# Two graph layers on eight cores: epsilon inside the statistics, w1's low half on VectorE, 13 warm-ups, new orders

**Profile.** The page is one execution under the profiler, slowest core; times in us unless marked ns, Lnnn a source line. Parts: engine busy times, 40 slices in busy tenths (PEclk is TensorE's granted clock), DMA queues, the critical chain, the costliest instruction groups (busy, mean ns, idle before and its releaser), DMA issues.

```text
span 57.8 us, 1130 instructions; the slowest of 8 cores (57.2 to 57.8 us)
## 1 busy us (share of the span) xinstructions
PE 53.7 (93%) x398; PEld 48.3 (84%) x398; DVE 41.3 (71%) x122; ACT 33.1 (57%) x70; POOL 27.7 (48%) x33
## 2 busy tenths in 40 slices
PE   1999999999999999999999999999999999999900
PEld 0333398989999999899999999999999999898800
DVE  1069325979946286986679879999999989816930
ACT  5300957169477954714569667595689997433000
POOL 4004526850048899799739997993004000062000
PEclk9999999999999999999999999999999999999999
DMA  0597979993200000000000000000000000001582
GB/s 0 186 277 105 252 238 338 342 305 148 91 0 0 0 0 0 0 6 0 0 0 0 11 0 6 0 0 0 0 0 0 0 11 0 0 0 75 224 334 93
DMA packets 2885, 4.40 MB, mean 76 GB/s; under 512 B 320, under 2 KB 1216, under 8 KB 2880
## 3 DMA queue, kind: packets, MB, share of 16 engines
q1 hardware_dynamic: 2880, 4.33, 24.8%
HBM read 3.28 MB, written 1.05 MB: 75 GB/s over the span
## 4 chain that ended last, share of the span: by engine, by line
PE 93%; DVE 1%; issue 1%
PE psum L522 62%; PE psum L534 11%; PE psum L600 6%; PE psum L553 6%; PE psum L631 3%; PE psum L542 3%; PE psum L675 1%; DVE x_pair L486 1%; DVE zeros L380 0%; PE psum L669 0%
## 5 line engine op out<-in xcount | busy, mean ns | idle before, releaser
L270 POOL TENSOR_TENSOR rstd<-ve,minus_half 128x2 f32<-128x2 f32 x8 | 6.1, 758 | 12.2 <-DVE ve L406 12.1
L304 ACT ACTIVATE h<-x_pair,shift,rstd 128x256 f32<-128x256 f32 x16 | 8.6, 594 | 5.1 <-DVE shift L411 5.1
L396 DVE BATCH_NORM_STATS2 stats<-x_pair 128x6 f32<-128x256 f32 x16 | 6.0, 417 | 2.4 <-DMA x_pair<-in_x 2.3
L534 PE MATMUL psum<-zeros 128*128 128x512 bf16 x16 | 6.5, 598 | 1.2 <-DVE zeros L380 1.2
L534 PEld LDWEIGHTS psum<-zeros 128*128 128x128 bf16 x16 | 2.2, 143 | 5.0 <-issue 3.9
L286 POOL TENSOR_TENSOR feat_lo<-feat,feat_hi 128x512 fp32r<-128x512 f32 x4 | 5.6, 1393 | 1.0 <-DVE feat_hi L432 0.9
L277 POOL TENSOR_TENSOR x_pair<-x_pair,b_all 128x512 f32<-128x512 f32 x4 | 5.9, 1480 | 0.0
L522 PE MATMUL psum<-w_hi,feat_hi 128*128 128x256 f32 x32 | 5.5, 293 | 0.1
L265 POOL TENSOR_TENSOR w_lo<-w_raw,w_hi 128x512 fp32r<-128x512 f32 x3 | 3.9, 1287 | 3.1 <-DVE w_hi L384 3.1
L522 PE MATMUL psum<-w_hi,feat_lo 128*128 128x256 f32 x32 | 5.1, 283 | 0.0
L320 ACT ACTIVATE feat<-psum,first 128x256 f32<-128x256 f32 x8 | 3.4, 471 | 3.1 <-PE psum L522 3.1
(11 more groups left out here) (81 smaller groups left out, 146.2 us busy)
## 6 DMA issues: line engine op xcount, KB each, us to landing
x_pair<-in_x SPq DMA_DIRECT2D x4, 256.0 KB, 4.7
w_raw<-in_w SPq DMA_DIRECT2D x3, 256.0 KB, 6.3
out<-x_pair SPq DMA_DIRECT2D x3, 256.0 KB, 2.2
qk<-in_qkT SPq DMA_DIRECT2D x2, 256.0 KB, 8.3
aT<-in_adjT SPq DMA_DIRECT2D x3, 128.0 KB, 6.2
wv_raw<-in_wv SPq DMA_DIRECT2D x1, 256.0 KB, 7.8
out<-x_pair SPq DMA_DIRECT2D x2, 128.0 KB, 2.1
first<-in_first SPq DMA_DIRECT2D x1, 134.0 KB, 4.7
```

The costliest lines, as they stand in the source:

```text
L270: pool.tensor_tensor(rstd[p][:], ve[p][:], minus_half[:], ALU.pow).then_inc(rstd_made[layer], 1)
L304: nc.scalar.activation(dst[p][:, g], x_pair[p][:, g], ACT.Relu, bias=shift[p][:, g:g + 1], scale=rstd[p][:, g:g + 1]).then_inc(made, 1)
L396: last = nc.vector.bn_stats(stats[p][:, g, :], x_pair[p][:, g, :])
L534: nc.tensor.matmul(psum[:, BANKS - 1, :], zeros[:, 0:P], zeros[:], start=True, stop=True)
```

**Starting point.**

| what | value |
| --- | --- |
| time, median of 3 runs | 60.07 us (59.4 to 60.7) |
| the profiled execution's own time | 59.65 us |
| its span on the slowest core | 57.8 us (cores: 57.2 to 57.8) |
| TensorE busy | 53.7 us, 93% of the span |
| VectorE busy | 41.3 us, 71% |
| ScalarE busy | 33.1 us, 57% |
| GpSimd busy | 27.7 us, 48% |
| share of TensorE in the chain that ended last | 93% |
| granted TensorE clock, mean of cores | 0.996 to 1.00 |

**Reference program.**

```python
h = jnp.maximum(_layernorm(x, axis=-1), 0.0)          # (x - m) / sqrt(v + 1e-5)
h = relu(adj @ (h @ W1) + b1)
h = relu(adj @ (h @ W2) + b2)
x = x + adj @ (h @ W3) + b3
h = jnp.maximum(_layernorm(x, axis=-1), 0.0)
q, k = jnp.split(h @ Wqk, 2, axis=-1)
v = h @ Wv
agg = adj @ (k * mask[:, :, None])
w = inv_scale * mask * einsum('bid,bid->bi', q, agg)
x = x + softmax(w, axis=1)[:, :, None] * v
```

**Modification.** The statistics of a row get a third tuple, whose count and mean are zero and whose third entry is epsilon times 256, so that the aggregation of the tuples gives the variance with epsilon in it; the separate addition (`ve`) is gone. VectorE writes those constants at the start. The low half of w1 is subtracted on VectorE instead of GpSimd. w1 is loaded ahead of the second adjacency. There are 13 warm-ups instead of 16, and the steps of all engines stand in a new order, with new PSUM banks.

```diff
--- before.py
+++ after.py
@@ -35,30 +35,30 @@
 
 STORE_ORDER = (0, 1, 2)
 SP_ORDER = """
-x:0 x:1 first:0 adj:1 weight:w1 weight:w2 x:2 adj:2 weight:w3 x:3 adj:3 qk:0 qk:1 b3:0 weight:wv
+x:0 x:1 first:0 weight:w1 adj:1 weight:w2 x:2 adj:2 weight:w3 x:3 adj:3 qk:0 qk:1 b3:0 weight:wv
 """
 PE_ORDER = """
-warm:16 zT:0/0 zT:1/1 o1:0/2 o1:1/3 s2:0/4 s2:1/5 zT:2/6 o2:0/7 o1:2/0 o2:1/1 zT:3/2 s3:0/3 s2:2/4 m:0/5 o2:2/6 x1:0/7
-o1:3/0 s3:1/1 m:1 s2:3/3 x1:1/4 s3:2/2 h2T:0/6 o2:3/7 x1:2/0 t:0/1 s3:3/5 h2T:1/3 agg:0/4 x1:3/2 agg:1/7 v:0/6 v:1/0
-h2T:2/5 t:1/4 t:2/2 h2T:3/3 agg:2/7 turn_w:0/1 agg:3/5 t:3/4 turn_p:0/7 v:2/1 v:3/3 turn_w:1/5 v:4/2 v:5/7 turn_p:1/6
-v:6/4 v:7/0
+warm:13 zT:0/0 zT:1/1 o1:0/2 o1:1/3 s2:0/4 s2:1/5 o2:0/6 zT:2/7 o2:1/0 o1:2/1 m:0/2 s3:0/3 s2:2/4 zT:3/5 x1:0/6 s3:1/7
+o1:3/0 m:1 o2:2/1 x1:1/3 s2:3/4 s3:2/5 h2T:0/6 o2:3/7 x1:2/0 t:0/1 s3:3/3 h2T:1/2 agg:0/4 x1:3/5 v:0/6 v:1/7 h2T:2/0
+agg:1/3 t:1/4 t:2/5 h2T:3/2 turn_w:0/1 agg:2/3 agg:3/0 t:3/4 turn_p:0/3 v:2/2 v:3/1 turn_w:1/0 v:4/5 v:5/3 turn_p:1/6
+v:6/4 v:7/7
 """
 ACT_ORDER = """
-h:0 h:1 zT_hi:0 zT_hi:1 o1:0 o1:1 h:2 s2:0 s2:1 zT_hi:2 o2:0 h:3 o1:2 o2:1 s3_hi:0 zT_hi:3 s2:2 o2:2 o1:3 s3_hi:1 h2:0
-m_hi:0 h2m_hi:0 s2:3 s3_hi:2 h2T_hi:0 o2:3 h2:1 h2m_hi:1 s3_hi:3 agg:0 h2T_hi:1 h2:2 agg:1 h2T_hi:2 h2m_hi:2 h2:3
+h:0 h:1 zT_hi:0 zT_hi:1 o1:0 o1:1 s2:0 h:2 s2:1 o2:0 zT_hi:2 o2:1 o1:2 h:3 s3_hi:0 zT_hi:3 s2:2 s3_hi:1 o1:3 o2:2 h2:0
+m_hi:0 h2m_hi:0 s2:3 s3_hi:2 h2T_hi:0 o2:3 h2:1 h2m_hi:1 s3_hi:3 h2T_hi:1 agg:0 h2:2 h2T_hi:2 h2m_hi:2 agg:1 h2:3
 h2m_hi:3 h2T_hi:3 agg:2 exp:0 agg:3 p_col:0 scale_v:0 exp:1 p_col:1
 """
 DVE_ORDER = """
-stats1:0 aggr1:0 stats1:1 aggr1:1 shift1:0 aT_hi:0 shift1:1 w_hi:w1 zT_lo:0 w_hi:w2 zT_lo:1 stats1:2 aggr1:2 o1_hi:0
-o1_lo:0 shift1:2 aT_hi:1 o1_hi:1 o1_lo:1 aT_hi:2 stats1:3 aggr1:3 shift1:3 w_hi:w3 zT_lo:2 o2_hi:0 o1_hi:2 o1_lo:2
-s3_lo:0 w_hi:wv zT_lo:3 o2_hi:1 x1:0 stats2:0 aggr2:0 shift2:0 o1_hi:3 o2_hi:2 o1_lo:3 s3_lo:1 m_lo:0 x1:1 stats2:1
-aT_hi:3 s3_lo:2 aggr2:1 h2T_lo:0 o2_hi:3 shift2:1 x1:2 stats2:2 aggr2:2 h2m_lo:0 s3_lo:3 h2m_lo:1 x1:3 shift2:2
-stats2:3 h2T_lo:1 aggr2:3 weigh:0 shift2:3 h2T_lo:2 h2m_lo:2 weigh:1 h2m_lo:3 least:0 h2T_lo:3 inverse:0 weigh:2
+stats1:0 aggr1:0 stats1:1 aggr1:1 shift1:0 shift1:1 aT_hi:0 w_hi:w1 w_lo:w1 zT_lo:0 aT_hi:1 w_hi:w2 zT_lo:1 stats1:2
+w_hi:w3 o1_hi:0 aggr1:2 o1_lo:0 aT_hi:2 o1_hi:1 shift1:2 o1_lo:1 stats1:3 aggr1:3 zT_lo:2 o2_hi:0 shift1:3 o1_hi:2
+o2_hi:1 o1_lo:2 s3_lo:0 aT_hi:3 zT_lo:3 w_hi:wv x1:0 s3_lo:1 stats2:0 aggr2:0 o1_hi:3 o1_lo:3 shift2:0 o2_hi:2 x1:1
+m_lo:0 stats2:1 aggr2:1 s3_lo:2 h2T_lo:0 shift2:1 o2_hi:3 x1:2 stats2:2 aggr2:2 h2m_lo:0 shift2:2 s3_lo:3 h2m_lo:1
+x1:3 h2T_lo:1 stats2:3 aggr2:3 weigh:0 shift2:3 h2T_lo:2 weigh:1 h2m_lo:2 h2m_lo:3 least:0 h2T_lo:3 inverse:0 weigh:2
 weigh:3 least:1 inverse:1 out:1 out:2 out:3
 """
 POOL_ORDER = """
-pow1:0 pow1:1 w_lo:w1 w_lo:w2 pow1:2 pow1:3 w_lo:w3 minus_mask:0 aT_lo:0 o2_lo:0 aT_lo:1 add_b3:0 w_lo:wv add_b3:1
-o2_lo:1 pow2:0 o2_lo:2 aT_lo:2 add_b3:2 add_b3:3 pow2:1 o2_lo:3 aT_lo:3 pow2:2 pow2:3 add_v:0
+pow1:0 pow1:1 aT_lo:0 w_lo:w2 pow1:2 add_b3:0 pow1:3 w_lo:w3 o2_lo:0 minus_mask:0 o2_lo:1 aT_lo:1 add_b3:1 aT_lo:2
+w_lo:wv add_b3:2 pow2:0 o2_lo:2 aT_lo:3 add_b3:3 pow2:1 o2_lo:3 pow2:2 pow2:3 add_v:0
 """
 
 
@@ -121,9 +121,8 @@
         aT = [first[:, 0:GB * P].rearrange("p (g n) -> p g n", g=GB)] + [sb(f"aT{p}", [P, GB, P]) for p in range(1, PAIRS)]
         aT_hi = per_pair("aT_hi", [P, GB, P], F32R)
         aT_lo = per_pair("aT_lo", [P, GB, P], F32R)
-        stats = per_pair("stats", [P, GB, 6])
+        stats = per_pair("stats", [P, GB, 9])
         mv = per_pair("mv", [P, GB, 2])
-        ve = per_pair("ve", [P, GB])
         rstd = per_pair("rstd", [P, GB])
         shift = per_pair("shift", [P, GB])
         h = per_pair("h", [P, GB, F])
@@ -182,8 +181,9 @@
         weight_lo_made = sems("weight_lo_made", WEIGHTS + ("m",))
 
 
-        stats_made, mv_made, ve_made, rstd_made, shift_made = (
-            sems(n, (1, 2)) for n in ("stats_made", "mv_made", "ve_made", "rstd_made", "shift_made"))
+        eps_made = sem("eps_made")
+        stats_made, mv_made, rstd_made, shift_made = (
+            sems(n, (1, 2)) for n in ("stats_made", "mv_made", "rstd_made", "shift_made"))
         h_made, h2_made = sem("h_made"), sem("h2_made")
         b3_added = sem("b3_added")
         aT_hi_made, aT_lo_made = sem("aT_hi_made"), sem("aT_lo_made")
@@ -266,8 +266,8 @@
 
             def power(layer, p):
 
-                pool.wait_ge(ve_made[layer], p + 1)
-                pool.tensor_tensor(rstd[p][:], ve[p][:], minus_half[:], ALU.pow).then_inc(rstd_made[layer], 1)
+                pool.wait_ge(mv_made[layer], p + 1)
+                pool.tensor_tensor(rstd[p][:], mv[p][:, :, 1], minus_half[:], ALU.pow).then_inc(rstd_made[layer], 1)
 
             def add_b3(p):
 
@@ -378,10 +378,18 @@
         @block.vector
         def _(dve):
             nc.vector.memset(zeros[:], 0.0).then_inc(zeros_made, 1)
+            for p in range(PAIRS):
+                nc.vector.memset(stats[p][:, :, 6:8], 0.0)
+                last = nc.vector.memset(stats[p][:, :, 8:9], EPS * F)
+            last.then_inc(eps_made, 1)
 
             def weight_high(name):
                 dve.wait_ge(weight_loaded[name], 16)
                 nc.vector.tensor_copy(hi[name][:], raw[name][:]).then_inc(weight_hi_made[name], 1)
+
+            def weight_low(name):
+                dve.wait_ge(weight_hi_made[name], 1)
+                nc.vector.tensor_tensor(lo[name][:], raw[name][:], hi[name][:].bitcast(F32), ALU.subtract).then_inc(weight_lo_made[name], 1)
 
             def m_low(_):
                 dve.wait_ge(weight_hi_made["m"], 1)
@@ -393,17 +401,17 @@
                 else:
                     dve.wait_ge(x1_made, p + 1)
                 for g in range(GB):
-                    last = nc.vector.bn_stats(stats[p][:, g, :], x_pair[p][:, g, :])
+                    last = nc.vector.bn_stats(stats[p][:, g, 0:6], x_pair[p][:, g, :])
                 last.then_inc(stats_made[layer], 1)
 
             def mean_variance(layer, p):
 
+                if layer == 1 and p == 0:
+                    dve.wait_ge(eps_made, 1)
                 dve.wait_ge(stats_made[layer], p + 1)
                 for g in range(GB):
                     last = nc.vector.bn_aggr(mv[p][:, g, :], stats[p][:, g, :])
                 last.then_inc(mv_made[layer], 1)
-                dve.wait_ge(mv_made[layer], p + 1)
-                nc.vector.tensor_scalar(ve[p][:], mv[p][:, :, 1], EPS, None, ALU.add).then_inc(ve_made[layer], 1)
 
             def shift_of(layer, p):
 
@@ -486,7 +494,7 @@
                     nc.vector.scalar_tensor_tensor(out=x_pair[p][:, g], in0=ps_v(GB * p + g), scalar=p_col[q][:, first + g:first + g + 1],
                                                    in1=x_pair[p][:, g], op0=ALU.mult, op1=ALU.add).then_inc(out_made, 1)
 
-            step = {"w_hi": weight_high, "m_lo": m_low, "stats1": lambda p: statistics(1, p), "stats2": lambda p: statistics(2, p),
+            step = {"w_hi": weight_high, "w_lo": weight_low, "m_lo": m_low, "stats1": lambda p: statistics(1, p), "stats2": lambda p: statistics(2, p),
                     "aggr1": lambda p: mean_variance(1, p), "aggr2": lambda p: mean_variance(2, p),
                     "shift1": lambda p: shift_of(1, p), "shift2": lambda p: shift_of(2, p), "aT_hi": aT_high, "o1_lo": o1_low,
                     "zT_lo": zT_low, "o1_hi": o1_high, "o2_hi": o2_high, "s3_lo": s3_low, "x1": residual, "h2m_lo": h2m_low,
```

**Effect.** The edit saved 0.54% of the run time.

| | before | after |
| --- | --- | --- |
| time, median of 22 executions each | 59.88 us (lowest 59.39) | 59.51 us (lowest 59.09) |
| the profiled execution's own time | 59.65 us | 59.96 us |
| its span on the slowest core | 57.8 us | 58.2 us (core 2) |
| its spans on the other seven cores | 57.2 to 57.7 us | 57.1 to 57.4 us |

The ratio is 0.9946 with a 95% interval of 0.9923 to 0.9969: faster by half a per cent, which is 0.3 to 0.4 us and well within 2%. All ratios leave out executions that lie more than 1.5% above their kernel's fastest, so a ratio and a median can differ.

A forecast was written before the change was run, and what follows sets the result against it. TensorE was taken as the bound, busy 53.7 of 57.8 us. A 1.2 us gain at the start, less 0.4 for the slower clock and 0.4 for a hole, left 0.4 us out of 60.07: 59.7 us, range 58.9 to 60.5.

The forecast's parts named there:

- Three of sixteen warm-ups are 1.2 us: At TensorE's start: dropping three of sixteen warm-ups frees 3/16 of 6.54 us, so the start gives 1.2 us at most.
- Products ahead of 7 us run at the slower clock: 0.4 us: At TensorE's start: real products moved ahead of about 7 us run at the lower clock level, giving back about 0.4 us.
- VectorE's new order leaves a hole of 0.4 us before s2 of pair 0: Two statistics (0.83 us) and w3's 0.43 us cast, put ahead of the first pair's o1_hi, leave TensorE a 0.4 us hole.
- VectorE subtracts in 0.7 us what took 1.27: At the start: w1's low half, finished at 9.56 us on GpSimd, comes earlier, as VectorE needs about 0.7 us, not 1.27.

**Why the prediction was right in size and wrong in its terms.**

The forecast was 59.7 us, no change within 2%, from a sum of three terms: 1.2 us gained, 0.4 us given back to the slow clock, 0.4 us given back to a hole. The time is 59.51 us and the net gain 0.3 to 0.4 us, so range and total hold. But none of the three terms has the size that it was given, and two gains that were measured aren't among them: that the errors cancelled to the right total is luck.

**The main cause of the outcome.** TensorE's work is the same and nearly without holes, so only small waits could go. Two did. The first is w1's place among the loads: o1 of pair 0 (the first pair's product with w1) waited for that transfer, with a cast and a subtraction behind it. With w1 loaded one place sooner and nothing else changed in the kernel before, the time fell from 59.79 to 59.55 us and a core's mean span (averaged over cores and executions) by 0.13 us (95%: 0.04 to 0.21); its cast starts at 7.51 instead of 7.81 us on average over the cores of one execution. With w1 loaded one place later again in the changed kernel, the mean span rose by 0.19 us (0.10 to 0.28), and the cast starts at 8.02 instead of 7.37 us. The second is the stretch from s2 of pair 0 (o1 times w2) to VectorE's last operation, 42.16 us before and 42.01 after. It comes from epsilon inside the statistics (the tuple) and the new orders together: with the separate addition put back into the changed kernel it was 42.18 us, with the new orders alone 42.17, with the tuple alone 42.49.

**"Three of sixteen warm-ups are 1.2 us."** This step failed; it is the mis-sized term. Three warm-ups less were worth 0.07 us of mean span in the kernel before and 0.08 us in the changed one, both hardly clear of the scatter. Two things were missed. The chain of the page was that of core 1, where 16 warm-ups ran until the first aggregation at 7.56 us. On other cores of the same execution they were over sooner; core 0 of the kernel before:

```profile
1.18 5.25 PE L534 MATMUL psum<-zeros 128*128 128x512 bf16 x16 [1.18 <-DVE zeros L380]
6.92 1.13 PE L553 MATMUL psum<-first,h 128*128 128x128 f32 x8 [0.48 <-ACT h L304]
...
9.86 0.39 PE L522 MATMUL psum<-feat_hi,w_lo 128*128 128x256 f32 x1 [0.28 <-POOL w_lo L265]
```

There the last three warm-ups were 0.22 us apart instead of 0.43, so that even by themselves they were 0.65 us and not 1.2; so it was on cores 3, 4, 5 and 6. And something else became ready behind them almost as late. TensorE waited for h on cores 0, 3 and 4 (0.29 to 0.56 us) and for w1's low half on cores 0, 4, 5 and 6 (0.18 to 0.55 us); even on core 1 that low half, at 9.56 us, was only 0.56 us ahead of the pass that reads it (10.12). A stretch at the head of one core's chain was priced as if nothing stood behind it.

**"Products ahead of 7 us run at the slower clock: 0.4 us."** This step failed too. The warm-ups do begin at the lower level: they are 0.43 us apart for 512 columns, which is the rate of 1.2 GHz, though the granted clock column says 1.00 throughout. But no real product was found at it. Core 0 of the changed kernel, where all thirteen warm-ups were 0.43 us apart:

```profile
1.18 5.54 PE L542 MATMUL psum<-zeros 128*128 128x512 bf16 x13 [1.18 <-DVE zeros L380]
7.17 1.13 PE L561 MATMUL psum<-first,h 128*128 128x128 f32 x8 [0.46 <-ACT h L304]
```

Its first eight products are 0.11 us apart from the second on, as on every core of both kernels, also on core 7 of the changed kernel, where they begin at 6.47 us. They took 1.13 us where core 1 of the kernel before has 1.05, because the first spacing is 0.18 us; that is so on core 0 of the kernel before as well, behind sixteen warm-ups. So the term was 0.1 us at most.

**"VectorE's new order leaves a hole of 0.4 us before s2 of pair 0."** Right in what causes it, in part, and wrong in size. Of the two statistics and w3's cast that the prediction puts ahead of o1_hi, the statistics stood there before the change as well; only the cast is new. With the new orders alone, s2 of pair 0 started 0.34 us later on average. In the whole change the hole was left on two cores of eight, 0.21 us on core 1 and 0.47 us on core 7, which is 0.09 us on average. On these two VectorE waits for w3 to land; core 7 of the changed kernel:

```profile
11.48 0.43 DVE L388 CAST w_hi<-w_raw 128x512 fp32r<-128x512 f32 x1 [0.54 <-DMA w_raw<-in_w]
11.83 0.42 DVE L432 CAST feat_hi<-feat 128x512 fp32r<-128x512 f32 x1
...
12.39 0.71 PE L530 MATMUL psum<-w_hi,feat_hi 128*128 128x256 f32 x4 [0.47 <-DVE feat_hi L432]
```

**"VectorE subtracts in 0.7 us what took 1.27."** Right where GpSimd was idle (0.69 us), 1.10 us where it wasn't, and worth nothing either way: with this subtraction back on GpSimd, the mean span was the same 57.14 us.

**What the prediction left out.** It had no term for the 0.15 us behind s2, and it counted the earlier w1 as a part of the 1.2 us instead of as a gain of its own. It also didn't price the second adjacency, now one place later: on core 2 of the profiled execution TensorE waited 1.13 us for it.

What stays open: the parts aren't additive. One at a time in the kernel before, w1's place and 13 warm-ups gained 0.13 and 0.07 us of mean span, while the tuple lost 0.25 us and the orders about 0.3 (two executions, uncertain by as much), yet all together gained about 0.4. That total compares executions that were not all taken on one chip, and the kernel before differs by 0.06 us from chip to chip. Which of the new orders' moves makes the tuple pay was not tried.

**What to carry to other kernels.**

- Before a stretch at the head of the chain is priced, read what else becomes ready behind it, on all cores: here warm-ups priced at 1.2 us were worth 0.1 us, because on most cores h or a weight's load, cast and subtraction ended as late.
- In a list-scheduled kernel, removing a short operation shifts all that follows it on its engine, and may push a neighbour into a GpSimd operation. Order and removal have to be measured together: each of the two made this kernel slower alone (0.5% for the removal; 0.2 to 2.1% for the orders, on two executions).
- Of several loads awaited at the start, try first the one with the longest work behind it, and judge the place by the mean over many executions, not by one trace: here the single trace showed no gain where twelve executions gave 0.13 us.

**What the runs showed of the hardware that was not expected.**

- Small VectorE operations stretched to the end of a GpSimd operation that had begun before them, or 0.15 us beyond it: from 0.15 to 1.21 us and from 0.17 to 0.63 us for 2 elements a partition, from 0.27 to 1.25 us for a cast of 256. The first reads two tiles, the other two read only one.
- The warm-ups change from 0.43 to 0.22 us apart at a different moment on each core of one execution: in the kernel before at 4.5 us on core 0 and 7.1 us on core 1.
- The same load lands very differently from core to core in one execution. With the second adjacency first, w1's cast began between 7.48 and 8.91 us on the eight cores, which is more than the whole change is worth.
- The aggregation over nine values a row instead of six costs almost nothing: two took 0.27 us instead of 0.25.
